# One tanh of ScalarE placed behind the rest values and a key-row copy instead of ahead of them, in a gated delta-rule block

## What was changed

In the slot function of ScalarE, `tanh(f, 2)` moves from directly behind `k_products(f)` to directly behind `k_rows(f)`. The two rest-value activations of the prefix item `p1` and the copy of the full item's key rows thus stand ahead of it. No operation is added or taken away, and no other engine's order changes. Head and tail are as before.

```diff
                     first_tap(f, 3)
                     k_products(f)
+                if p1 is not None:
+                    rest_values(p1, 0)
+                if f is not None:
+                    k_rows(f)
                     tanh(f, 2)
-                if p1 is not None:
-                    rest_values(p1, 0)
-                if f is not None:
-                    k_rows(f)
                     for e in range(0, 2):
                         k_square(f, e)
                     q_square(f, 0)
```

More of the change, by code:

```diff
@@ L1094, in slot @@
                     k_products(f)
-                    tanh(f, 2)
                 if p1 is not None:
@@ L1099, in slot @@
                     k_rows(f)
+                    tanh(f, 2)
                     for e in range(0, 2):
```

## What the kernel has to compute

```python
h = layernorm(x) * (1 + ca) + sa
mixed = silu(causal_conv1d(h @ W_qkv, conv_w, conv_b))     # 4 taps; channels: query, key, 2 x value per key head
q, k, v = split(mixed)                                     # q, k are l2-normalised per head
beta = sigmoid(h @ W_b)
g = -exp(A_log) * softplus(h @ W_a + dt_bias)
for t in range(S):                                         # per value head
    state = state * exp(g[t])
    delta = beta[t] * (v[t] - k[t] @ state)
    state = state + outer(k[t], delta)
    out[t] = q[t] @ state
attn = (rmsnorm(out) * gamma * sigmoid(h @ W_z)) @ W_out
x = x + ga * attn
x = x + gb * ffn(layernorm(x) * (1 + cb) + sb)
```

## Where the time went without the edit

| what | value |
|---|---|
| measured time, two runs | 967.82 and 1060.38 us (median 1014.1) |
| profiled execution: its time, its span | 961.58 us, 960.0 us |
| cores, span | 951.5 to 960.0 us |
| mean granted TensorE clock per core | 0.979 to 0.987 |
| TensorE matmul busy | 894.4 us, 93% |
| VectorE busy | 806.1 us, 84% |
| ScalarE busy | 749.7 us, 78% |
| GpSimd busy | 398.3 us, 41% |
| chain that ended last | TensorE 57%, ScalarE 14%, VectorE 11%, issue 10% |

### One profiled run, no edit

One profiled execution on the slowest core, in us unless ns is written; L12 is line 12 of the kernel. 1 busy time (PEld: TensorE's weight loads), 2 busy tenths in 40 slices (PEclk: granted clock), 3 DMA queues, 4 the chain that ended last, 5 costly groups with the idle time before them and its releaser, 6 DMA issues.

```text
span 960.0 us, 32659 instructions; the slowest of 8 cores (951.5 to 960.0 us)
## 1 busy us (share of the span) xinstructions
PE 894.4 (93%) x10804; PEld 645.8 (67%) x10804; DVE 806.1 (84%) x2056; ACT 749.7 (78%) x2384; POOL 398.3 (41%) x636
## 2 busy tenths in 40 slices
PE   5858998999999999999999999999999999998898
PEld 3644566666676767777767767676677677676687
DVE  3598998899999999999989999899999999883442
ACT  2676888979898989888898989898989888875420
POOL 3123144444444536345445444553535442533400
PEclk9877999999999999999999999999999999999999
DMA  5143322323333323232332333332332333124000
GB/s 169 51 98 72 90 64 64 87 67 90 67 66 71 72 58 85 68 89 65 66 86 66 90 68 89 68 56 61 82 71 62 86 64 64 23 30 154 37 1 22
DMA packets 185172, 68.17 MB, mean 71 GB/s; under 512 B 172816, under 2 KB 173328, under 8 KB 184752
## 3 DMA queue, kind: packets, MB, share of 16 engines
q1 hardware_dynamic: 183712, 65.31, 29.3%
q10 hardware_dynamic: 1296, 0.79, 0.3%
HBM read 54.79 MB, written 7.08 MB: 64 GB/s over the span
## 4 chain that ended last, share of the span: by engine, by line
PE 57%; ACT 14%; DVE 11%; issue 10%; DMA 4%; POOL 2%; SPq 1%; ACTq 1%; DVEq 0%; POOLq 0%
PE pb L2241 14%; PE y L2315 5%; PE x_ L2391 5%; PE x_ L2416 4%; DVE cv_th L1507 4%; PE x_ L2428 4%; PE pb L2264 3%; PE pb L2287 2%; PE q_ L2401 2%; PE v_ L2299 2%; ACT vs L885 2%; ACT us_end L946 2%; PE pb L2834 2%; PE j_ L2381 2%; PE v_ L2310 1%
## 5 line engine op out<-in xcount | busy, mean ns | idle before, releaser
L1507 DVE SCALAR_TENSOR_TENSOR cv_th<-raw,conv_par,cv_th 128x512 f32<-128x512 f32 x336 | 251.7, 757 | 23.1 <-ACT cv_th L838 14.1
L2241 PE MATMUL pb<-ht,wa 128*128 128x512 f32 (+1 forms) x512 | 242.2, 576 | 4.1 <-ACT vs L885 2.8
L2241 PEld LDWEIGHTS pb<-ht,wa 128*128 128x128 f32 x512 | 90.5, 198 | 42.2 <-issue 35.5
L834 ACT ACTIVATE raw<-pb 128x512 f32<-128x512 f32 x112 | 66.6, 594 | 37.9 <-PE pb L2241 36.1
L593 POOL TENSOR_TENSOR gt<-ob,sg 128x256 f32<-128x256 f32 x64 | 56.6, 884 | 90.2 <-PE v_ L2310 87.6
L838 ACT ACTIVATE cv_th<-pb,conv_par 128x512 f32<-128x512 f32 x112 | 87.2, 779 | 1.3
L946 ACT ACTIVATE us_end<-x_,sca 128x128 f32<-128x128 f32 x224 | 70.9, 374 | 17.0 <-PE x_ L2416 16.3
L599 POOL TENSOR_SCALAR ssq<-ssq 128x2 f32<-128x2 f32 x64 | 25.0, 390 | 138.3 <-ACT squares_o L958 137.4
L1635 DVE SCALAR_TENSOR_TENSOR rn<-x_,table,vs 128x128 f32<-128x128 f32 x224 | 69.6, 340 | 13.7 <-PE x_ L2391 13.0
L885 ACT ACTIVATE vs<-pb,sca 128x128 f32<-128x128 f32 x256 | 73.6, 407 | 9.3 <-PE pb L2287 6.8
L2428 PE MATMUL x_<-us_end,ktok 128*128 128x256 f32 x224 | 72.8, 407 | 8.4 <-ACT us_end L946 6.2
(11 more groups left out here) (205 smaller groups left out, 2125.1 us busy)
## 6 DMA issues: line engine op xcount, KB each, us to landing
wa<-w_qkv SPq DMA_DIRECT2D x32, 512.0 KB, 5.1
gm<-g_scratch SPq DMA_DIRECT2D x16, 512.0 KB, 4.8
pt<-g_scratch SPq DMA_DIRECT2D x16, 512.0 KB, 4.9
wc<-w_c SPq DMA_DIRECT2D x16, 512.0 KB, 4.2
l_scratch<-lt SPq DMA_DIRECT2D x128, 32.0 KB, 1.7
t16t<-t_scratch SPq DMA_DIRECT2D x32, 128.0 KB, 2.4
minv<-turned SPq DMA_DIRECT2D x128, 32.0 KB, 2.0
blocks<-l_scratch SPq DMA_DIRECT2D x64, 32.0 KB, 2.7
```

Source lines behind the costliest of these rows:

```text
L1507: dve.scalar_tensor_tensor(out=cv[:, i, :], in0=raw[:, i, TAIL - j:TAIL - j + TOK], scalar=conv_par[:, a.k, i, j:j + 1], in1=cv[:, i, :], ...
L2241: last = mm(PB[i % 2][:, 0:tokens.stop - tokens.start], wa[a.p][:, k, i * P:(i + 1) * P], ht[a.half][:, k, tokens], start=(k == 0), stop=( ...
```

## Measured

New time over old: 1.0153, so slower.

Over 11 runs the changed kernel took 976.34 us in the median, over 10 runs the kernel before took 962.05 us; the ratio is 1.0153 with a 95% interval of 1.0114 to 1.0192. The kernel is 1.5% slower. The ratio leaves out three runs of 1056 to 1086 us (in the one of the changed kernel, four cores had a granted clock of 0.81), and the median of 1014.1 us shown ahead is the mean of one of them (1060.38 us) and an ordinary run.

The account below looks back on a forecast made before the run. TensorE, busy for 93% of the span, was taken to set the pace. A loss of 14 x 0.8 = 11 us, some given back, was taken as 10 us: from 965 us to 975 us, range 961 to 987 us.

Parts of the forecast that it names:

- The gain of 0.35 us per slot at TensorE's state product: TensorE's wait for the rest values: they come 0.5 us earlier, and no more than 0.35 us can be won there.
- The loss on VectorE: VectorE's product needing the tanh: stands still about 0.9 us, delaying everything behind it; each slot loses about 0.8 us on TensorE.
- Some of the 0.8 us per slot is given back later in the slot, so 10 us in all: TensorE's later waits in the slot: some of 14 x 0.8 = 11 us is given back, so 10 us is taken.
- The rival that VectorE absorbs its delay and only the 0.35 us count (960 us): VectorE's queue takes up its delay before TensorE needs the state: 14 x 0.35 = 5 us less, near 960 us.
- The starting point of 965 us, halfway between a profiled and a measured run: Time before the change, for the whole kernel: 965 us, from 961.6 us profiled and 967.8 us lower measured time.

## Afterwards

### Why the prediction was right in its mechanism, and where its size was off

The main cause of the 1.5% (962.05 to 976.34 us) is a wait of VectorE. Measured from the start of TensorE's product for the corrected values, the tanh now ends 1.0 us later in each slot (a slot is the stretch of 51.6 us that the program repeats 14 times). VectorE, which had no gap there, stands still for 0.80 us until the tanh is done, and what is behind it in its queue comes 0.9 us late. The state update of the prefix item is in that queue, and TensorE's key product reads its result: it had started 0.2 us behind the update's end before the change, and now TensorE stands idle for 1.08 us until it comes. TensorE, busy for 92% of the span, loses 0.87 us per slot: 14 x 0.87 = 12.2 us of the 14.3 us. With ScalarE's new order kept and only VectorE's wait filled with a tap and a solver step, the kernel was back at 1.0019 times the time before (0.9990 to 1.0047).

- **The gain of 0.35 us per slot at TensorE's state product**: right. The list of waits has 6.2 us for the rest values before and 1.2 us after, and the state product came 0.5 us earlier. None of it lasted, as was said: it went into the wait for the state update, which came to 1.08 us.
- **The loss on VectorE**: right. A stop of about 0.9 us was forecast for the product that needs the tanh; the trace has 0.80 us, and the product starts 0.9 us late. "Perfetto Trace Analysis" in the Trainium skill, section "Per-instruction lifecycle: what the profiler-reported window actually captures", says that ScalarE and VectorE are strict first-in, first-out. By that rule a ready solver step or tap can't pass the waiting product, and the trace agrees: the tap starts 0.60 us and the solver step 1.27 us after the product, and moving the two ahead of it by hand took TensorE's wait from 1.08 to 0.32 us.
- **Some of the 0.8 us per slot is given back later in the slot, so 10 us in all**: this step failed. Nothing was given back. TensorE's key product was 0.73 us late. It then held TensorE for 0.1 us longer than before, about 0.04 us came at the next product for the corrected values, and this delay of 0.87 us stayed until the slot's end. TensorE's other waits, on which the step had counted, did not shrink: worked out from the rows of all cores over 12 slots, those of over 0.15 us add up to 0.61 us per slot before and 0.66 us after. Nor did serving the key product first help. With the state update put ahead of VectorE's product, the key product had no wait at all, but TensorE then waited 1.00 us for the next chunk's right side, and the kernel still took 1.0129 times the time before.
- **The rival that VectorE absorbs its delay and only the 0.35 us count (960 us)**: it did not come. The state update is only the third VectorE instruction behind the product that waits, and it starts 0.88 us late. VectorE does have gaps later in the slot, one of 0.90 us among them, but it waits there for TensorE, and that gap was as long after the change.
- **The starting point of 965 us, halfway between a profiled and a measured run**: 3 us too high, the median before being 962.05 us. The predicted 975 us is near the measured 976.34 us by luck, because this error and the 4 us by which the loss was undersized go opposite ways. The loss was forecast at 10 us (1.0%) and measured at 14.3 us (1.5%).
- **A term that was not in the sum**: TensorE's clock. On three of the eight cores of the changed kernel, the slowest one among them, the last full slot took 52.3 us instead of 50.5 to 50.6 us, as the granted clock fell behind the new wait (below). That is 1.8 us on these cores, but it can't simply be added to the 12.2 us, as the slowest core before had irregular slots of its own (one of 53.4 us). From the first to the last of the 16 state updates, the least disturbed core took 759.8 us before and 772.3 us after, 12.5 us more.
- **What is left of the 14.3 us**: about 2 us, not shown to have one cause. Of the ten runs of the changed kernel that the ratio compares, the three longest (980.47 to 983.85 us) had two cores with a granted clock of 0.954 to 0.959, where all cores of the other seven had 0.974 or more. These seven took 974.5 us in the mean, 12.5 us above the 962.0 us of the eight runs before.

### What to carry to other kernels

When a result is made later so that another comes earlier, ask first which in-order queue waits for the later one and whether that queue has a gap: up to its next gap the whole delay reaches everything behind it, also what needs neither of the two. A gap further on helps only if it is not a wait for the engine that is being held up. Where one consumer of such a queue is served first and the wait only moves to the next consumer, the queue is the limit, and moving single results ahead does not help; here it left 1.3% of the 1.5%. What helps is to place ready work of the same engine ahead of the instruction that would wait; here one tap and one solver step, 0.76 us of work, took away nearly all of a cost of 1.5%.

### What the runs showed of the hardware

TensorE's clock fell within the repeated stretch. On core 5, the slowest of the changed kernel, TensorE waited 1.62 us for the state update in the last full slot (1.08 us in the slots ahead of it). The table by stretch of the changed kernel shows the granted clock (PEclk) around it, of which 1.00 is the upper level of 2.4 GHz and 0.5 the lower of 1.2 GHz:

```profile
core 5: us, PE busy (x) PEld busy (x) DVE busy (x) ACT busy (x) POOL busy (x), PEclk, DMA share, GB/s
790.00:794.40 4.40, 4.40 (x106) 3.91 (x101) 3.31 (x10) 4.33 (x12) 2.22 (x4) 1.00 0.68 196
794.40:796.50 2.10, 0.48 (x13) 0.21 (x3) 2.10 (x5) 1.36 (x10) 1.38 (x2) 1.00 0.04 8
796.50:798.20 1.70, 1.70 (x10) 1.65 (x11) 1.67 (x7) 1.07 (x5) 1.62 (x2) 0.82 0.02 5
798.20:801.70 3.50, 3.49 (x74) 2.79 (x72) 2.29 (x6) 1.18 (x4) 1.15 (x5) 0.60 0.00 0
801.70:804.00 2.30, 2.17 (x43) 1.89 (x44) 1.51 (x6) 1.89 (x7) 0.00 (x0) 1.00 0.04 11
```

The output projection behind the wait took 1.91 us on core 5; on core 2, where TensorE had waited 1.55 us and kept its clock, it took 1.03 us (the row of core 5, then that of core 2):

```profile
798.23 1.91 PE L2315 MATMUL y<-wc,got 128*128 128x256 f32 x4
...
788.35 1.03 PE L2315 MATMUL y<-wc,got 128*128 128x256 f32 x4
```

Between 125 us and 810 us of the span the changed kernel has seven such falls of the clock on six cores, the kernel before one on one core, and the changed kernel with VectorE's wait filled one on one core. Four of the seven come right behind a wait of 1.33 to 1.62 us for the state update, the place where the change made TensorE wait. The other three come behind a wait of 1.76 to 1.85 us in the middle of another group of matmuls, for which the profile shows no releaser and which is not shown to come from the change. So longer waits can cost TensorE more than their own length, though not on every core: in the last full slot all eight cores waited 1.55 to 1.62 us for the state update, and three lost their clock while three others, with waits of 1.61 us, kept it. What decides between them is not shown.

The page "TensorE: Matmul & The Clock Gate" of the Trainium skill says in "Part 1: The HAM clock gate (the "warmup" mystery)" that the clock is gated between a state of 1.2 GHz and one of 2.4 GHz by how busy the engine has been recently. The trace agrees: the shares of 0.82 and 0.60 are mixes of both levels over a stretch, and the seven falls of the changed kernel follow waits.

A second finding is that a wait can cost TensorE more than its own length at the upper clock level too. With no wait ahead of the key product, the next group of matmuls starts 0.43 to 0.44 us behind its start; after a wait of 0.32, 0.59 or 1.08 us it is 0.53 to 0.54 us. At the state product there is no such difference: 0.63 us with the old wait of 0.35 us and 0.63 to 0.64 us without. The cause is not shown.
